# Attention on one core: both value products of a step moved behind all of its scores

### What does this kernel compute?

```python
query = qt_c + qt_r                      # (4, 16, 1024, 8)
key = kt_c + kt_r
value = heads(ct_kv @ Wu_v_w + Wu_v_b)
attn = jnp.einsum('bhqd,bhkd->bhqk', query, key) / scale
attn = jax.nn.softmax(attn, axis=-1)
out = jnp.einsum('bhqk,bhkd->bhqd', attn, value)
...
return out @ Wo_w + Wo_b
```

### What was edited?

In each step all four pairs of a maxima product and a score come first, with the `turn` after the second pair as before. Then both parts of the last step's value products follow. Before, one part followed each two pairs. No instruction is added or removed, and no wait is written differently.

```diff
                                 scores(s, 2 * t + c)
                         if t == 0 and s % KC == TURN and s // KC + 1 < NUNITS:
                             turn(s // KC + 1)
-                        if s >= 1:
-                            values(s - 1, t)
+                    if s >= 1:
+                        for part in range(2):
+                            values(s - 1, part)
```

### Where does the old version spend its time?

How to read it: one execution, slowest core, us unless ns; L and a number is a source line. 1 busy time by engine, 2 the same in 40 slices (tenths; PEclk the granted TensorE clock), 3 DMA queues, 4 the chain that set the end, 5 groups by cost and what they waited for, 6 DMA issues and landing times. The chain is left out here.

```text
span 1141.2 us, 23772 instructions
## 1 busy us (share of the span) xinstructions
PE 1034.7 (91%) x9049; PEld 495.8 (43%) x9049; DVE 929.1 (81%) x1461; ACT 787.7 (69%) x1536; POOL 316.5 (28%) x460
## 2 busy tenths in 40 slices
PE   6888699578789999999999999999999989998997
PEld 4787598554332222222222222222222238767755
DVE  7987454378979999999999999999999917766645
ACT  4543433144566999999999999999999994444421
POOL 4731378367630000000000000000000007056463
PEclk9998899878987999999999999999999999999999
DMA  8011366416640101111011101110110000713323
GB/s 247 1 34 41 92 195 177 127 29 184 196 183 3 30 7 26 31 30 28 6 30 32 30 3 30 30 30 4 29 30 3 3 2 1 206 43 86 101 55 94
DMA packets 60695, 71.67 MB, mean 63 GB/s; under 512 B 9892, under 2 KB 39716, under 8 KB 60072
## 3 DMA queue, kind: packets, MB, share of 16 engines
q1 hardware_dynamic: 55784, 60.30, 19.3%
q0 software_dynamic: 4800, 9.86, 3.5%
HBM read 45.02 MB, written 25.05 MB: 61 GB/s over the span
## 5 line engine op out<-in xcount | busy, mean ns | idle before, releaser
L1522 DVE TENSOR_REDUCE mx<-p_psA 128x1 f32<-128x1024 f32 x492 | 562.6, 1214 | 10.6 <-PE p_psA L1690 10.5
L1623 ACT ACTIVATE h<-p_psS 128x512 f32<-128x512 f32 x984 | 527.6, 596 | 35.2 <-PE p_psS L1746 20.0
L1777 PE MATMUL p_acc<-h,p_V 128*32 128x256 f32 x4096 | 325.9, 392 | 14.0 <-ACT attn L1601 13.3
L1746 PE MATMUL p_psS<-Q,K 51*128 51x512 bf16 x984 | 302.3, 384 | 0.3 <-DMA Q<-m_rows 0.3
L1690 PE MATMUL p_psA<-K,Q 48*128 48x512 bf16 x984 | 299.2, 385 | 2.5 <-DVE mx L1522 1.7
L1777 PEld LDWEIGHTS p_acc<-h,p_V 128*32 128x32 f32 x4096 | 82.9, 108 | 208.6 <-ACT h L1623 105.0
L1427 POOL TENSOR_TENSOR mr<-zeros,mx 128x16 f32<-128x16 f32 x32 | 7.2, 224 | 541.1 <-DVE mx L1522 531.7
L1690 PEld LDWEIGHTS p_psA<-K,Q 48*128 48x128 bf16 x984 | 54.4, 94 | 207.6 <-DVE mx L1522 160.7
L1746 PEld LDWEIGHTS p_psS<-Q,K 51*128 51x128 bf16 x984 | 59.8, 93 | 10.0 <-ACT h L1623 9.0
L1108 DVE TENSOR_TENSOR f_h<-f_bank,b 128x512 f32<-128x512 f32 x39 | 27.0, 692 | 40.9 <-PE f_bank L1176 40.9
L1068 ACT ACTIVATE f_h1T<-f_h 128x512 f32<-128x512 f32 x39 | 24.5, 629 | 29.8 <-DVE f_h L1108 29.8
(11 more groups left out here) (366 smaller groups left out, 1510.5 us busy)
## 6 DMA issues: line engine op xcount, KB each, us to landing
f_w<-in_w SPq DMA_DIRECT2D x39, 256.0 KB, 3.4
Q<-q_rows SPq DMA_DIRECT2D x32, 192.0 KB, 4.7
K<-k_rows SPq DMA_DIRECT2D x32, 192.0 KB, 5.0
result<-f_shared_kept SPq DMA_DIRECT2D x11, 256.0 KB, 2.3
result<-f_y SPq DMA_DIRECT2D x9, 256.0 KB, 3.3
hrows<-h SPq DMA_DIRECT2D x4, 516.0 KB, 7.0
x<-in_x SPq DMA_DIRECT2D x4, 512.0 KB, 5.6
w<-in_w SPq DMA_DIRECT2D x1, 2048.0 KB, 8.0
```

The lines of the kernel that those rows point to most:

```text
L1522: dve.tensor_reduce(mx[v % 2][:, h, qt:qt + 1], psA[t][:], AX.X, ALU.max).then_inc(a_max, 1)
L1623: act.activation(pt[s % 2][:, head_at(s, j), :], psS[k % 3][:], ACT.Exp, scale=INV_SCALE).then_inc(s_out, 1)
L1746: pe.matmul(psS[k % 3][:], K[g % NBUF][rows, h // 2, kc * P:(kc + 1) * P], Q[g % NBUF][rows, h // 2, half * 512:(half + 1) * 512], start=T ...
L1777: mm = pe.matmul(acc[VW * h:VW * (h + 1), cols], V[:, v0 + h * (HD + 1):v0 + h * (HD + 1) + VW], pt[s % 2][:, h, cols], start=(kc == 0 and ...
```

### What were the times without the change?

| | before |
|---|---|
| median of 3 runs | 1149.51 us |
| the profiled execution's own time | 1143.06 us |
| its span | 1141.2 us |
| TensorE (PE) busy | 1034.7 us, 91% |
| VectorE (DVE) busy | 929.1 us, 81% |
| ScalarE (ACT) busy | 787.7 us, 69% |
| GpSimd (POOL) busy | 316.5 us, 28% |
| mean granted TensorE clock | 0.965 |

### What was predicted before the run?

The prediction took the score ring's loop as the bound: 0.39 + 0.10 + 0.60 + 0.05 + 0.32 + 1.14 = 2.60 us against 2.27, +81 us over 246 steps. It took +77: 1226 us, range 1187 to 1248.

### Faster or slower?

Change in run time: +4.6%.

The changed kernel takes 1202.78 us (median of 9 runs, 1200.25 to 1207.77) against 1151.03 us before (10 runs, 1147.73 to 1152.30). The ratio is 1.0461, with a 95% interval of 1.0443 to 1.0479: slower by about 52 us. The profiled execution took 1198.69 us with a span of 1196.9 us; its mean granted clock is 0.968, against 0.965 before.

A forecast was written before the change was run, and what follows sets the result against it.

The forecast's parts named there:

- the wait lies on a loop: Main loop: fourth score waits for the step's first exponential; loop 2.60 us against 2.27, +0.33 us in each of 246 steps.
- the maxima fit beside the loop: VectorE in each step: maxima need 1.21 us each at most, two of them 2.42 us, beside the 2.60 us loop.
- The terms for the score, the pause before ScalarE starts, the exponential with its release, and the way from the fourth score to the values: Loop parts: first score 0.39 us, pause 0.10, exponential 0.60, release about 0.05 (an estimate), fourth score to value part 0.32.
- in a step with a turn the fourth score waits for the second exponential: In the 31 steps with a turn, this wait costs a few tenths of a us more each.
- The term that was mis-sized: End of the loop on PE: two value parts, 1.14 us, from 0.57 us for one.
- its other case: Second of two adjacent value parts costs about 0.43 us, following its own kind: loop 2.46 us, loss about 47 us.
- The step before: Main loop of the old order: 44 maxima in 50 us, or about 2.27 us for a step.
- The changed step: Main loop of the new order: the loop from first score through both value parts, 2.60 us.
- the +81 of its own sum: Whole kernel: +0.33 us in each of 246 steps makes +81 us; the forecast then took +77 us.
- The strongest way to the other side: Fewer value/score changes free PE time, hiding the ring's wait; DVE's idle of about 10 us goes: 1142 us; faster 0.03.

### Why was the prediction right in direction and range, and too high in its point?

The main cause of the 52 us: the order puts all four scores of a step ahead of the value products, and the scores go into a ring of three buffers, each of which is free again only after ScalarE's exponential of it. So the fourth score waits for the first exponential, the value products wait behind it, and the next step's first score behind them. Score to exponential 0.49 us, exponential and release 0.65 us, fourth score to values 0.32 us, both value parts 1.00 us: a loop of 2.46 us in place of a step of 2.21 us. Shortening only the first exponential of each step to half its columns brought the kernel from 1202.8 to 1157.9 us. The same cut on the fourth exponential, which is not on the loop, left it at 1201.5 us. In the old order the cut on the first exponential gave 3.7 us.

- That the wait lies on a loop and makes the kernel slower: right, and shown. It also scales: with three quarters of the columns the exponential was 0.11 us shorter, the step 0.10 us, and the kernel took 1176.6 us.
- That the maxima fit beside the loop: right for this kernel. With each maximum over half its columns it took 1199.4 us, while VectorE's busy time in 50 us fell from 46.5 to 25.7 us. Their price was not: two were taken as 2.42 us at most, from the 1.21 us recorded for one, but three without a pause take 3.48 us, which makes 2.27 us for two. They are a near second bound: once the first exponential was short, halving the maxima as well took the kernel from 1157.9 to 1149.1 us.
- The terms for the score, the pause before ScalarE starts, the exponential with its release, and the way from the fourth score to the values, 1.46 us in sum: right, measured 0.49 + 0.65 + 0.32 = 1.46 us. That in a step with a turn the fourth score waits for the second exponential: right as well (it started 0.05 us after that exponential ended), but no time was put on it in the sum.
- The term that was mis-sized: two value parts were taken as 1.14 us, twice the 0.57 us of one part between products of the other kind. Back to back they take 1.00 us, so the second costs 0.43 us. The prediction had that as its other case, a loop of 2.46 us and +47 us, and chose wrongly between the two. At eight steps in each of 30 units, 0.14 us is 34 us.
- Smaller errors partly cancel. The step before was taken as the mean 2.27 us by counting 44 maxima in 50 us; over a whole unit it is 18.52 / 8 = 2.32 us, which is 11 us less of loss. The changed step was taken as the bare loop, while the turn and ScalarE's copy of the accumulator, once in each unit, add 0.49 + 0.13 us to a unit of eight, 0.08 us a step, or 19 us more. So 0.33 - 0.14 - 0.05 + 0.08 = 0.22 us a step, and 0.225 us was measured (1.80 / 8). In us of the whole that is 81 - 34 - 11 + 19 = 55, against 55.7 us between the profiled spans and 52 us between the medians. The point was +77 and not the +81 of its own sum, with no reason given.
- The strongest way to the other side, that fewer changes between kinds of products free TensorE, is real in size, 0.14 us a step on the loop, and by that estimate it is why the loss is 52 and not some 85 us. But the freed time lies within the loop and could not undo the wait of the ring. Nor was there much to win: at 2.27 us for two, the 16 maxima of a unit fill about 18.2 of the 18.52 us that a unit took before, which leaves some 10 us in 30 units (an estimate). Another gain was not foreseen: the wait for the copied accumulator, 0.51 us of a unit before, fell to 0.13 us.

The Trainium skill, in "Perfetto Trace Analysis", section "Optimization Strategy", says that the same gap repeated on the engine that should be saturated can mean that there is too little on-chip memory for the next tile, as with too few buffers. This case agrees: the weight load of a score is held up for an exponential 23 times in 50 us after the change, 3 times before. The number of buffers is the same in both; the order made it too small.

That the second of two adjacent value parts is 0.14 us cheaper was read from the traces; why it is was not tested. A fourth score buffer was not tried: as declared, the maxima take two tiles of 1024 columns, the scores three of 512 and the accumulator one of 512, 4096 columns of float32 in all. By the Trainium skill, "PSUM — Partial Sum Buffer", section "PSUM: the matmul accumulator", that is all eight banks of 2 KiB; no run here shows that limit.

### What carries over to other kernels?

Count how many tiles a new order produces before the work that gave the consumer its time. If it is more than the ring holds, the last of them waits for the first tile's consumer, and all that follows in the same queue is added to the wait; here that turned three engines that were each nearly full (49.5, 48.7 and 47.7 us of 50) into a loop with 0.40 us of ScalarE's idle time in each step. To find which wait is on the loop, shorten the same work at two places: 0.21 us off the first tile gave 45 us, 0.21 us off the fourth gave 1 us, less than the spread of its runs.

Price adjacent groups of one kind by a row in which they are adjacent, or carry both prices in the range; and take the time of a step over a whole period of the schedule, so that its odd steps are in it.

### What was not expected of the hardware?

- TensorE's busy time does not show that it waits. It was 48.69 us of 50 before and 48.91 us after, while the matmul records in that stretch went from 527 to 471. The fourth score started 0.33 us after the product ahead of it, whose record of 0.38 us covers that gap. The idle time of VectorE and ScalarE showed the loss.
- An exponential over 512, 384 and 256 columns took about 597, 489 and 382 ns: some 0.84 ns a column and 0.17 us besides. The Trainium skill, "ScalarE: Activation LUTs", section "Rules for kernel authors", tells to budget about 0.83 ns an element and, with the bias as a pointer operand, about 0.3 us for the instruction. The slope agrees; these exponentials are given no bias, and their fixed part is smaller.
- A maximum over 1024 columns is recorded with 1.21 us, but three in a row took 3.48 us, 1.13 us from one to the next. The record of one instruction overstates what a row of them costs.
- Two groups of eight value matmuls cost 1.00 us together where they are adjacent, and 0.57 us each where two pairs of score and maxima products stand between them.
